# A two-layer graph kernel: another order of the calls on four engines

**Trace summary.** How to read it: one execution, slowest core, us unless ns; L and a number is a source line. 1 busy time by engine, 2 the same in 40 slices (tenths; PEclk the granted TensorE clock), 3 DMA queues, 4 the chain that set the end, 5 groups by cost and what they waited for, 6 DMA issues and landing times.

```text
span 76.4 us, 1381 instructions; the slowest of 8 cores (72.4 to 76.4 us)
## 1 busy us (share of the span) xinstructions
PE 61.4 (80%) x426; PEld 57.3 (75%) x426; DVE 53.9 (71%) x197; ACT 35.9 (47%) x102; POOL 29.7 (39%) x51
## 2 busy tenths in 40 slices
PE   5991059899914999899999999999999999888300
PEld 2190058899904999799999999999999899777100
DVE  1000780868391446997978898988998999998970
ACT  6000649485043634139029685148317759752200
POOL 4000706034008307237333523730455438937350
PEclk9999755599975559999999999999999999997555
DMA  0648899889851000000000000010002000040044
GB/s 3 169 115 193 288 304 314 200 97 256 286 196 63 0 0 0 4 0 0 0 0 0 13 0 0 0 38 31 9 0 69 0 0 4 0 137 4 0 137 138
DMA packets 5623, 5.86 MB, mean 77 GB/s; under 512 B 624, under 2 KB 4720, under 8 KB 5616
## 3 DMA queue, kind: packets, MB, share of 16 engines
q1 hardware_dynamic: 5616, 5.78, 26.9%
HBM read 4.72 MB, written 1.05 MB: 76 GB/s over the span
## 4 chain that ended last, share of the span: by engine, by line
PE 45%; DVE 14%; DMA 14%; SPq 13%; issue 4%; POOL 3%; ACT 3%; POOLq 1%; DVEq 0%
PE layer L870 27%; DMA xt_in<-in_xt 14%; PE xg_bank L870 6%; PE vo_banks L870 5%; SPq L240 2%; DVE y L804 2%; PE xg_bank L1010 2%; SPq L256 2%; DVE stats L811 2%; DVE v_lo L765 2%; POOL t_lo L332 1%; SPq L246 1%; SPq L249 1%; SPq L266 1%; PE layer L989 1%
## 5 line engine op out<-in xcount | busy, mean ns | idle before, releaser
L870 PE MATMUL layer<-w_hi,xt_hi 128*128 128x256 f32 (+1 forms) x48 | 16.1, 336 | 4.9 <-DVE w_lo L590 4.5
L870 PE MATMUL layer<-w_lo,xt_hi 128*128 128x256 f32 (+1 forms) x48 | 14.7, 306 | 0.0
L870 PE MATMUL layer<-w_hi,xt_lo 128*128 128x256 f32 (+1 forms) x48 | 14.5, 303 | 0.0
L870 PEld LDWEIGHTS layer<-w_hi,xt_hi 128*128 128x128 f32 x48 | 10.5, 218 | 5.3 <-issue 5.2
L870 PEld LDWEIGHTS layer<-w_lo,xt_hi 128*128 128x128 f32 x48 | 10.5, 218 | 0.0
L870 PEld LDWEIGHTS layer<-w_hi,xt_lo 128*128 128x128 f32 x48 | 10.3, 214 | 0.0
L350 POOL TENSOR_TENSOR x_bv<-x,bv_all 128x256 f32<-128x256 f32 x8 | 5.9, 760 | 5.7 <-DVE y L804 3.1
L572 DVE TENSOR_TENSOR w_lo<-w_raw,w_hi 128x256 fp32r<-128x256 f32 x1 | 0.8, 820 | 7.2 <-ACT w_hi L387 7.2
L332 POOL TENSOR_TENSOR t_lo<-t_all,t_hi 128x256 fp32r<-128x256 f32 x3 | 2.5, 839 | 8.4 <-ACT t_hi L446 8.4
L370 POOL TENSOR_TENSOR rstd<-var_eps,minus_half 128x1 f32<-128x1 f32 x8 | 4.5, 571 | 2.2 <-DVE var_eps L821 2.2
L339 POOL TENSOR_TENSOR rstd<-var_eps,minus_half 128x2 f32<-128x2 f32 x4 | 2.8, 706 | 5.6 <-DVE var_eps L719 5.6
(11 more groups left out here) (188 smaller groups left out, 210.8 us busy)
## 6 DMA issues: line engine op xcount, KB each, us to landing
x_in<-in_x SPq DMA_DIRECT2D x4, 256.0 KB, 8.5
out<-y_out SPq DMA_DIRECT2D x8, 128.0 KB, 1.7
w_raw<-in_Wk SPq DMA_DIRECT2D x3, 256.0 KB, 5.7
xt_in<-in_xt SPq DMA_DIRECT2D x3, 256.0 KB, 8.7
adjt_in<-in_adjt SPq DMA_DIRECT2D x4, 128.0 KB, 8.9
wv0t_raw<-in_Wv0t SPq DMA_DIRECT2D x1, 256.0 KB, 2.8
xt_in<-in_xt SPq DMA_DIRECT2D x2, 128.0 KB, 5.7
wq_raw<-in_Wq SPq DMA_DIRECT2D x1, 256.0 KB, 6.8
```

Source lines behind the costliest of these rows:

```text
L870: last = mm(to, s, m, start=start and n == 0, stop=stop and n == len(terms) - 1, skip_group_check=True)
```

**Timings so far.**

| what | value |
|---|---|
| time, median of 3 runs | 77.59 us (77.22 to 77.94) |
| profiled execution, span of the slowest core | 76.4 us (core 6) |
| spans of the eight cores | 72.4 to 76.4 us |
| mean granted TensorE clock, core 6 and core 3 | 0.868 and 0.964 |
| TensorE matmul busy | 61.4 us (80%) |
| VectorE busy | 53.9 us (71%) |
| ScalarE busy | 35.9 us (47%) |
| GpSimd busy | 29.7 us (39%) |

**Task.**

```
x: (64, 128, 256), adj: (64, 128, 128)
# layer 0, for each graph
Xw = x @ Wv + bv
e = leaky_relu(sj[None, :] + si[:, None] + ab, 0.2)   # sj, si = Xw @ halves of aw
T = adj * exp(e);  T = T / (rowsum(T) + 1e-12)
H = relu(x @ Wk[0] + (T x) @ Wk[1] + (T T x) @ Wk[2] + biases)
x1 = layernorm(x + H)
# layer 1
S = adj * exp((x1 Wq^T + bq) (x1 Wk^T + bk)^T)
out = layernorm(x1 + (S / rowsum(S)) @ (x1 Wv^T + bv))
```

**Change tried.** The last lines of four engine programs, which only list calls, are put in another order. On ScalarE `high_x(2)`, the copy of pair 2's input, moves from before `high_t(0)` to after `high_t(1)`; `high_m` moves ahead of `high_t(0)`. On TensorE `u_x(0)` and `u_x(1)` come before `z_(2)`, both `spread_s` come after `z_(3)`, and steps of the two graphs of a pair stand side by side more often. VectorE and GpSimd follow the same pattern. No call is added or dropped, and no wait inside a call is changed except as it follows from the order.

```
--- before.py
+++ after.py
@@ -371,11 +371,11 @@
                                         ALU.pow).then_inc(rstd2_set, 1)
 
 
-            low_w2(0); low_first_x(1); low_x(1); low_w(0); low_t(0); low_x(3); low_t(1); low_v_weights(1)
-            rstd1_(0); x1_bv_(0); alpha_(2); rstd1_(1); x1_bv_(1); low_wt(0); w(1); low_wt(1); low_t(3)
-            rstd2_(0); rstd1_(2); x1_bv_(2); rstd2_(1); rstd1_(3); low_wt(2); w(3); low_wt(3); w(4); low_wt(4)
-            w(5); rstd2_(2); low_wt(5); rstd2_(3); x1_bv_(3); w(6); w(7); low_wt(7); rstd2_(4); rstd2_(5)
-            rstd2_(6); rstd2_(7)
+            low_w2(0); low_first_x(1); low_x(1); low_w(0); low_t(0); low_t(1); low_x(3); rstd1_(0)
+            alpha_(2); rstd1_(1); low_v_weights(1); x1_bv_(0); x1_bv_(1); w(1); low_wt(0); low_wt(1)
+            low_t(3); rstd1_(2); x1_bv_(2); rstd2_(0); rstd2_(1); rstd1_(3); w(3); low_wt(2); low_wt(3)
+            w(4); low_wt(4); w(5); x1_bv_(3); low_wt(5); rstd2_(2); rstd2_(3); w(6); w(7); low_wt(7)
+            rstd2_(4); rstd2_(5); rstd2_(6); rstd2_(7)
 
         @block.scalar
         def _(act):
@@ -525,16 +525,16 @@
                                      scale=rstd2[:, r, i:i + 1]).then_inc(y_out_set[g], 1)
 
 
-            high_w2(0); high_w2(1); high_first_x(0); high_first_x(1); high_w(3); high_w(1); high_x(1)
-            high_qk(0); high_z(0); high_qk(1); e(0); high_z(1); high_w(0); high_z(2); high_z(3); e(1)
-            high_x(2); high_t(0); high_x(3); high_u(0); high_m(); high_u(1); high_v_weights(0); high_t(1)
-            high_v_weights(1); high_u(2); high_z(4); high_z(5); high_u(3); e(2); high_x1t(0); high_z(6)
-            high_g(0); x1_(3); high_t(2); high_z(7); e(3); e_score_(0); high_u(4); high_v(0); high_wt(0)
-            high_u(5); high_x1t(1); e_score_(1); high_wt(1); high_t(3); high_v(1); y_out_(0); high_u(6)
-            high_g(1); x1_(5); high_u(7); high_x1t(2); e_score_(2); high_v(2); high_wt(2); high_g(2)
-            e_score_(3); high_v(3); high_wt(3); high_x1t(3); e_score_(4); high_v(4); high_wt(4); e_score_(5)
-            high_v(5); e_c_(6); high_v(6); high_wt(5); high_last_g(0); high_last_g(1); e_c_(7); high_v(7)
-            y_out_(2); y_out_(3); e_score_(6); e_score_(7); high_wt(6); high_wt(7); y_out_(4)
+            high_w2(0); high_w2(1); high_first_x(0); high_w(3); high_first_x(1); high_w(1); high_z(0)
+            high_x(1); high_z(1); high_qk(0); high_qk(1); high_z(2); e(0); e(1); high_w(0); high_m()
+            high_z(3); high_t(0); high_t(1); high_x(2); high_u(0); high_u(1); high_u(2); high_u(3)
+            high_x(3); high_v_weights(0); high_z(4); high_z(5); e(2); high_x1t(0); high_t(2); high_g(0)
+            high_z(6); high_z(7); high_v_weights(1); e(3); high_u(4); high_u(5); x1_(3); e_score_(0)
+            e_score_(1); high_x1t(1); high_t(3); high_v(0); high_wt(0); high_v(1); high_wt(1); high_g(1)
+            x1_(5); high_u(6); high_u(7); high_x1t(2); high_g(2); e_score_(2); high_wt(2); e_score_(3)
+            high_v(2); high_v(3); high_wt(3); e_score_(4); high_v(4); high_x1t(3); high_wt(4); e_score_(5)
+            high_last_g(0); high_last_g(1); high_wt(5); high_v(5); high_v(6); e_c_(6); e_c_(7); high_v(7)
+            y_out_(0); e_score_(6); e_score_(7); high_wt(6); high_wt(7); y_out_(2); y_out_(3); y_out_(4)
 
         @block.vector
         def _(dve):
@@ -837,27 +837,27 @@
                                         ALU.subtract, ALU.mult).then_inc(y_out_set[g], 1)
 
 
-            low_w2(1); score_columns(); low_first_x(0); low_w(3); score_constants(); low_w(1); s_columns(0)
-            s_columns(1); low_qk(0); low_z(0); low_qk(1); s_columns(2); e_max_(0); s_columns(3); alpha_(0)
-            low_z(1); low_z(2); row_sum_eps_(0); row_inv_(0); low_z(3); e_max_(1); t_all_(0); alpha_(1)
-            split_biases(); low_x(2); row_sum_eps_(1); row_inv_(1); low_u(0); attention_columns(); low_u(1)
-            t_all_(1); low_m(); y1_(0); low_v_weights(0); stats1_(0); y1_(1); mean1(0); stats1_(1)
-            s_columns(4); mean1(1); var1(0); low_u(2); s_columns(5); low_z(4); x1_(0); x1_(1); low_z(5)
-            low_u(3); e_max_(2); y1_(2); low_x1t(0); stats1_(2); y1_(3); mean1(2); s_columns(6); stats1_(3)
-            row_sum_eps_(2); mean1(3); var1(1); row_inv_(2); low_z(6); shift1(3); x1_(2); t_all_(2)
-            s_columns(7); low_g(0); low_t(2); low_z(7); e_max_(3); alpha_(3); w(0); low_u(4); low_v(0)
-            row_sum_eps_(3); row_inv_(3); low_u(5); low_x1t(1); den_(0); den_inv_(0); t_all_(3); o_scale_(0)
-            y2_(0); stats2_(0); y1_(4); mean2(0); var2(0); stats1_(4); y1_(5); mean1(4); shift2(0); stats1_(5)
-            mean1(5); var1(2); low_v(1); low_u(6); shift1(5); x1_(4); den_(1); den_inv_(1); o_scale_(1)
-            low_g(1); low_u(7); y2_(1); y1_(6); stats2_(1); stats1_(6); mean2(1); low_x1t(2); var2(1); y1_(7)
-            mean1(6); stats1_(7); mean1(7); var1(3); w(2); y_out_(1); low_v(2); x1_(6); x1_(7); low_g(2)
-            den_(2); low_v(3); den_inv_(2); o_scale_(2); y2_(2); low_x1t(3); den_(3); stats2_(2); den_inv_(3)
-            mean2(2); o_scale_(3); var2(2); y2_(3); low_v(4); stats2_(3); low_v(5); mean2(3); shift2(2)
-            var2(3); low_v(6); low_last_g(0); shift2(3); low_last_g(1); den_(4); den_inv_(4); low_v(7)
-            den_(5); o_scale_(4); den_inv_(5); y2_(4); o_scale_(5); stats2_(4); y2_(5); mean2(4); low_wt(6)
-            den_(6); stats2_(5); den_inv_(6); var2(4); den_(7); o_scale_(6); mean2(5); den_inv_(7); y2_(6)
-            var2(5); o_scale_(7); stats2_(6); y2_(7); shift2(4); mean2(6); stats2_(7); var2(6); mean2(7)
-            var2(7); y_out_(5); y_out_(6); y_out_(7)
+            low_w2(1); score_columns(); low_first_x(0); low_w(3); score_constants(); s_columns(0); low_w(1)
+            low_z(0); s_columns(1); low_z(1); low_qk(0); low_qk(1); s_columns(2); s_columns(3)
+            split_biases(); low_z(2); e_max_(0); e_max_(1); alpha_(0); alpha_(1); row_sum_eps_(0)
+            row_inv_(0); row_sum_eps_(1); row_inv_(1); t_all_(0); low_z(3); t_all_(1); low_u(0); low_u(1)
+            low_u(2); low_u(3); attention_columns(); low_x(2); y1_(0); stats1_(0); mean1(0); y1_(1)
+            stats1_(1); low_m(); mean1(1); var1(0); s_columns(4); s_columns(5); low_z(4); x1_(0); y1_(2)
+            x1_(1); e_max_(2); y1_(3); stats1_(2); stats1_(3); s_columns(6); row_sum_eps_(2); row_inv_(2)
+            low_x1t(0); s_columns(7); t_all_(2); low_t(2); low_v_weights(0); low_z(5); mean1(2); low_g(0)
+            mean1(3); var1(1); low_z(6); low_z(7); shift1(3); x1_(2); e_max_(3); alpha_(3); low_u(4)
+            row_sum_eps_(3); row_inv_(3); low_u(5); t_all_(3); w(0); low_x1t(1); low_v(0); y1_(4)
+            stats1_(4); low_v(1); y1_(5); stats1_(5); mean1(4); den_(0); mean1(5); den_inv_(0); var1(2)
+            o_scale_(0); den_(1); den_inv_(1); o_scale_(1); shift1(5); x1_(4); low_g(1); low_u(6); y2_(0)
+            y2_(1); stats2_(0); mean2(0); low_u(7); var2(0); low_x1t(2); y1_(6); stats2_(1); stats1_(6)
+            mean2(1); var2(1); y1_(7); stats1_(7); mean1(6); mean1(7); var1(3); low_g(2); w(2); x1_(6)
+            x1_(7); low_v(2); low_v(3); y_out_(1); low_v(4); den_(2); low_x1t(3); den_(3); den_inv_(2)
+            den_inv_(3); o_scale_(2); o_scale_(3); y2_(2); y2_(3); stats2_(2); stats2_(3); mean2(2)
+            low_last_g(0); mean2(3); low_last_g(1); var2(2); var2(3); low_v(5); low_v(6); den_(4); shift2(0)
+            low_v(7); den_(5); den_inv_(4); shift2(2); den_inv_(5); o_scale_(4); shift2(3); o_scale_(5)
+            y2_(4); y2_(5); stats2_(4); den_(6); low_wt(6); stats2_(5); den_(7); den_inv_(6); mean2(4)
+            mean2(5); o_scale_(6); var2(4); var2(5); den_inv_(7); y2_(6); o_scale_(7); stats2_(6); shift2(4)
+            y2_(7); mean2(6); stats2_(7); var2(6); mean2(7); y_out_(5); var2(7); y_out_(6); y_out_(7)
 
         @block.tensor
         def _(pe):
@@ -1078,15 +1078,15 @@
                               [(v_hi[:, r, i], v_lo[:, r, i])], True, True).then_inc(o_mm, 1)
 
 
-            score_weights(); score_bias(); z_(0); z_(1); spread_s(0); z_(2); z_(3); u_x(0); spread_s(1)
-            row_sum_(0); u_x(1); spread_inv(0); m_products(); u(0); row_sum_(1); u(1); u_x(2); spread_inv(1)
-            h_x(0); h(0); h_x(1); h(1); u(2); z_(4); z_(5); u_x(3); u(3); spread_s(2); h_x(2)
-            x1_transposes(0); h(2); h_x(3); h(3); z_(6); row_sum_(2); g_(0); spread_inv(2); z_(7); u_x(4)
-            spread_s(3); u_x(5); vs(0); u(4); u(5); x1_transposes(1); row_sum_(3); vs(1); o(0); spread_inv(3)
-            h_x(4); h(4); h_x(5); h(5); u_x(6); u(6); g_(1); o(1); u_x(7); u(7); h_x(6); h(6)
-            x1_transposes(2); h_x(7); h(7); vs(2); g_(2); vs(3); o(2); x1_transposes(3); vs(4); o(3); vs(5)
-            values(6); last_g(0); last_g(1); values(7); o(4); o(5); scores(6); scores(7); den_mm(6); den_mm(7)
-            o(6); o(7)
+            score_weights(); score_bias(); z_(0); z_(1); u_x(0); u_x(1); z_(2); z_(3); spread_s(0)
```

(8 more changed lines are left out.)

**Outcome.** The kernel now needs 2.8% more time.

| | before | after |
|---|---|---|
| time, median of 4 executions | 77.56 us (77.22 to 77.94) | 79.64 us (79.29 to 80.97) |
| ratio to before, 95% interval | 1 | 1.0281 (1.0244 to 1.0318) |
| span of the profiled execution, slowest core | 76.4 us (core 6) | 77.5 us (core 5) |
| spans of the eight cores | 72.4 to 76.4 us | 75.1 to 77.5 us |

The change made the kernel 2.8% slower, about 2.1 us. Executions in which one half of the chip ran at a lower clock than the other are left out of the ratios; for two of the experiments too few were left for an interval, and they are told by the median of all their executions.

What follows compares the result with a forecast made beforehand. Early waits bound the slowest core, then nearly full VectorE, with TensorE full to 68 us. Of 4.5 us gained by h(3), 4.0 us passes on; less 1.5 us new waits leaves 2.5 us: 77.6 to 75.1 us, range 72.8 to 78.2 us.

Steps and rivals of the forecast that it cites:

- ScalarE's copy of pair 2's input no longer holds up `high_t(0)`: At the start: ScalarE no longer waits for input landing at 21.77 us before splitting pair 0's matrix; TensorE stood idle 2.60 us.
- Pair 0's attention starts about 3.4 us later: At the start: pair 0's score columns spread about 3.4 us later than 13.77 us; u(0) still starts near 24.0 us.
- The idle stretch is filled: TensorE early on: work fills its wait, full clock is kept, about 2.1 of 5 us at half clock come back.
- it hands on up to 4 us: After h(3): 4.5 us gained by then, but nearly full VectorE, its work unchanged, passes on at most about 4 us.
- New waits cost 1.5 us: Two full engines reordered in pairs should make new waits, put at 1.5 us and subtracted from the gain.
- The way to the other side that was named: Slower case, 79.0 us: waits at vs and o, clock falling again, pair 0's delay kept; slower by over 1%: 0.17.
- the gain forecast for the front, 4 us: From the start to h(3): 4.5 us gained, of which VectorE can hand on at most about 4 us.

**Why the prediction was wrong.**

The forecast was 75.1 us (72.8 to 78.2), faster; the kernel took 79.64 us, 2.8% more than the 77.56 us before.

**The main cause.** In the new GpSimd list three wide calls (`low_v_weights(1)`, `x1_bv_(0)`, `x1_bv_(1)`) stand behind `rstd1_(1)`, so they run in one block of 4.3 us beside VectorE's last four steps up to `alpha_(3)`. Those steps, all with operands in SBUF, took 3.68 us; with the three calls moved away they took 1.34 us. TensorE, by then ahead of VectorE, stood 2.17 to 2.21 us before `row_sum_(3)` on every core, and on seven of the eight its granted clock then fell (to 0.57 over 4 us on the slowest core); on the eighth it stayed full, and the rest of that core's work was 1.0 to 1.2 us shorter. With only these three GpSimd calls moved, the hole was gone, the clock stayed at 1.00, and the ratio to the kernel before went from 1.0281 to 0.9938: 2.7 us, the whole loss and a little more.

Step by step:

- *ScalarE's copy of pair 2's input no longer holds up `high_t(0)`, and TensorE's 2.60 us wait for pair 0's transition matrix goes.* Right. After the change no such wait is left. With the start of the old order put back and the rest new, the kernel took 82.78 us, 2.9 us more than with the new start by the ratios, and had waits of 3.9 us for the two transition matrices, 0.8 us of it at pair 1's, which neither order has by itself.
- *Pair 0's attention starts about 3.4 us later, and u(0) about as before, near 24.0 us.* Only roughly. The first spread of pair 0's columns came at 16.33 us on the slowest core, 2.6 us later than before, and u(0) at 25.40 us instead of 23.87 us. Counted from the first z product, as medians of the eight cores, u(0) came after 15.6 us, against 13.1 us before.
- *The idle stretch is filled, so the full clock is kept and 2.1 us come back.* Wrong. TensorE waited 0.80 us for `alpha_(1)` until 21.4 us, and the granted clock was 0.76 from 20 to 23 us and 0.67 from 23 to 26 us; `u_x(2)` and `u_x(3)`, which now stand ahead of u(0), ran mostly in that stretch. The stretch of half clock became shorter and did not go. `alpha_(0)` and `alpha_(1)` took 1.82 us together there beside GpSimd's `low_w(0)`, the second of them alone 1.49 us:

```profile
19.49 1.82 DVE L658 TENSOR_TENSOR alpha<-adjt_in,e_max 128x256 f32<-128x256 f32 x2
```

```profile
19.51 1.53 POOL L306 TENSOR_TENSOR w_lo<-w_raw,w_hi 128x512 fp32r<-128x512 f32 x1 [6.04 <-ACT w_hi L411]
```

- *VectorE's work is unchanged, so it hands on up to 4 us.* This is the step that failed. The sum took the duration of each VectorE step as fixed, whatever GpSimd did beside it, and has no term for GpSimd's list. Four steps took 2.3 us more than their 1.34 us, and TensorE stood 2.18 us for them. And VectorE's waits were not shortened by the new front: between the first z product and `row_sum_(3)` they sum to 9.4 us after and 8.7 us before (medians of the eight cores, summed from the timelines).
- *New waits cost 1.5 us.* Too small: the wait at `row_sum_(3)` alone is 2.18 us, with the fallen clock behind it. Further on, VectorE's waits rose from 0.6 to 3.2 us, while that part of the kernel got 0.7 us longer; the fallen clock alone accounts for that much. The way to the other side that was named (79.0 us, near the 79.64 us measured) had the clock falling once more, but because of waits at `vs` and `o`. The clock fell behind the wait for `alpha_(3)` instead, so the nearness of that figure is luck.

Where the time lies, in medians of the eight cores of one execution each, read from the timelines:

| stretch | before | after | after, three GpSimd calls moved |
|---|---|---|---|
| start to first z product | 10.5 us | 8.7 us | 9.0 us |
| first z product to `row_sum_(3)` | 32.8 us | 35.7 us | 33.4 us |
| `row_sum_(3)` to the end of VectorE | 29.5 us | 30.2 us | 29.7 us |

The second line carries the loss. In the third column its 33.4 us are still 0.6 us above the kernel before, so the gain forecast for the front, 4 us, is not there even without the bunching. The half clock at 20 to 26 us and VectorE's waits, told above, are what stands in its place, but neither was taken away by itself. The first line has a gain that the forecast had no term for: in four kernels with the new start the first z product began at 8.6 to 9.0 us, in four with the old one at 9.5 to 10.5 us. Which call of the start does that was not tried. From `x1_transposes(2)` to the end of VectorE it is 20.8 us in every kernel that has the new order there, and 20.0 us before; why was not tried either.

**What to carry to other kernels.**

An order of calls for several engines has to be read across engines: beside each wide GpSimd call, look which VectorE steps with all operands in SBUF will run, and put GpSimd's calls that nobody waits for into gaps, or beside steps that read PSUM. A call that can run early is best not put behind one that waits, since all that is held back then runs in one block. Where TensorE is ahead, the price of a late step is the hole and, on most cores here, the clock behind it, so the step that it waits for next should stand as far forward as its inputs allow.

**What the runs showed of the hardware.**

- VectorE's SBUF-only steps were held until the GpSimd instruction beside them ended, and did their own work behind it. The 128x1 `neg_shift` took 0.16 us alone and 1.14 us beside a 1.20 us GpSimd call, in three different orders of the kernel, and ended 0.02 us after it. A single 128x256 `alpha` took up to 1.49 us beside `low_w(0)`, against 0.42 us alone, and wherever it was held it ended 0.28 us after `low_w(0)`.
- Steps that read an operand from PSUM were not stretched beside the same GpSimd work: `u_lo` 0.41 us, `t_all` 0.41 us.
- Who comes first counts. In the kernel before, `alpha_(0)` began at 16.43 us, 0.04 us ahead of the same `low_w(0)`, and took 0.43 us; GpSimd's call then took 1.52 us, against 1.28 us on the cores where `alpha_(0)` began 0.3 us ahead of it. A start that is recorded first is not always enough: after the change `x` was recorded 0.02 us ahead of GpSimd's next call (42.41 and 42.43 us), but `neg_shift` ended only at 42.49 us, and `x` was held.
- After the change a wait of 2.18 us on TensorE was followed on the slowest core by a granted clock of 0.57 between 45 and 49 us, and matmuls of 256 columns took 0.41 us instead of 0.28 us at the lower level. The same wait, 2.17 to 2.21 us, was followed by a fall on seven cores and by none on the eighth. From `row_sum_(3)` to the end of VectorE it took 29.1 us on that one core and 30.1 to 30.3 us on the seven.
